# Cross attention on one core: VectorE combines the rows of a later pair ahead of splitting the turned rows

## What was changed

In each turn of the loop at i = 2 and 3, VectorE's queue now has `ready(i + 4)` ahead of `low(i + 2)`. Nothing else is changed: the same instructions run on the same buffers with the same waits.

```diff
@@ -1572,10 +1572,10 @@
                     norm(i - 1)
                     if i + 1 < PB:
                         queries_low(i + 1)
+                    if 1 < i < PB - 4:
+                        ready(i + 4)
                     if i + 2 < PB:
                         low(i + 2)
-                    if 1 < i < PB - 4:
-                        ready(i + 4)
                     if i == PB - 5:
                         layer_norm(ph, PB - 2)
```

## What the kernel has to compute

```python
x = x + 0.5 * ffn(layernorm(x), ...)     # 16 experts, top 2, and a shared expert
x = x + attn(layernorm(x), ...)
x = x + 0.5 * ffn(layernorm(x), ...)

def attn(hidden_states, Wq, Wk, Wv, Wo, W1, b1, W2, b2):     # 16 heads of 16
    initial = hidden_states[:, :256]
    remaining = hidden_states[:, 256:]
    comp = relu(initial @ W1 + b1) @ W2 + b2
    comp = comp.reshape(B, 64, 4, D).mean(axis=2)
    remaining_out = cross_attn(remaining, comp, Wq, Wk, Wv, Wo)
    initial_out = causal_self_attn(initial, Wq, Wk, Wv, Wo)
    return concatenate([initial_out, remaining_out], axis=1)
```

## Where the time went without the edit

| what | value |
|---|---|
| median of 3 runs | 1702.52 us (1702.05 to 1706.81) |
| the profiled execution's own time | 1700.45 us |
| its span | 1698.4 us |
| PE, TensorE matmul | 1410.5 us busy (83%) |
| DVE, VectorE | 1064.4 us (63%) |
| POOL, GpSimd | 818.3 us (48%) |
| ACT, ScalarE | 617.2 us (36%) |
| mean granted TensorE clock | 0.927 of full speed |

### One profiled run, no edit

One profiled execution on the slowest core, in us unless ns is written; L12 is line 12 of the kernel. 1 busy time (PEld: TensorE's weight loads), 2 busy tenths in 40 slices (PEclk: granted clock), 3 DMA queues, 4 the chain that ended last, 5 costly groups with the idle time before them and its releaser, 6 DMA issues. The chain is left out here.

```text
span 1698.4 us, 35931 instructions
## 1 busy us (share of the span) xinstructions
PE 1410.5 (83%) x11410; PEld 1199.5 (71%) x11411; DVE 1064.4 (63%) x3383; ACT 617.2 (36%) x1254; POOL 818.3 (48%) x1032
## 2 busy tenths in 40 slices
PE   3989999999997988888898888899886649899660
PEld 3878888999995657766685567799764439699650
DVE  4587775854447776777767776344668666574433
ACT  2333333444444433343324432244442213244320
POOL 4437747566664300221085004866544535756746
PEclk9999999999999999999899998999988859999885
DMA  3653414566565212412133012355634551466765
GB/s 113 180 170 104 133 68 143 163 160 181 172 156 164 62 58 93 130 52 76 63 100 97 29 57 81 99 181 170 184 92 147 158 162 63 123 154 179 202 189 176
DMA packets 175222, 215.77 MB, mean 127 GB/s; under 512 B 18800, under 2 KB 156144, under 8 KB 175088
## 3 DMA queue, kind: packets, MB, share of 16 engines
q0 software_dynamic: 28416, 77.63, 18.1%
q1 hardware_dynamic: 100976, 92.32, 16.9%
q10 hardware_dynamic: 45696, 44.05, 7.6%
HBM read 119.56 MB, written 94.37 MB: 126 GB/s over the span
## 5 line engine op out<-in xcount | busy, mean ns | idle before, releaser
L784 POOL DMA_INDIRECT rows_and_results<-normalised_by_token,rows_of_slots x336 | 319.5, 951 | 178.2 <-PE bank L1621 110.2
L1395 DVE TENSOR_TENSOR rows_transposed_low<-bank,rows_transposed_high 128x512 fp32r<-128x512 f32 x168 | 116.0, 691 | 236.8 <-ACT rows_transposed_high L903 236.4
L726 POOL DMA_INDIRECT gathered_results<-slot_results,slot x128 | 123.1, 962 | 259.0 <-DVE combined_rows L1460 176.1
L1638 PE MATMUL bank<-expert_gate_up_high,rows_transposed_high 128*128 x672 | 204.5, 304 | 28.3 <-DVE rows_transposed_low L1395 27.4
L799 POOL TENSOR_SCALAR keys_high<-iota,place_in_page_of_choice 128x128 fp32r<-128x128 f32 x90 | 55.3, 614 | 281.1 <-issue 213.4
L1639 PE MATMUL bank<-expert_gate_up_low,rows_transposed_high 128*128 x672 | 189.7, 282 | 0.0
L1640 PE MATMUL bank<-expert_gate_up_high,rows_transposed_low 128*128 x672 | 189.6, 282 | 0.0
L1797 PE MATMUL bank<-expert_down,hidden_work 128*128 x672 | 177.7, 387 | 3.2 <-DVE hidden_work L1411 2.2
L1638 PE MATMUL bank<-rows_transposed_high,shared_gate_up_high 128*128 128x256 f32 x512 | 160.1, 313 | 0.9 <-DVE hidden_work L1127 0.9
L1639 PE MATMUL bank<-rows_transposed_low,shared_gate_up_high 128*128 128x256 f32 x512 | 153.8, 300 | 0.0
L1640 PE MATMUL bank<-rows_transposed_high,shared_gate_up_low 128*128 128x256 f32 x512 | 153.6, 300 | 0.0
(11 more groups left out here) (277 smaller groups left out, 3688.9 us busy)
## 6 DMA issues: line engine op xcount, KB each, us to landing
slot_results<-rows_and_results ACTq DMA_DIRECT2D x168, 256.0 KB
partial_sums<-rows_and_results SPq DMA_DIRECT2D x96, 256.0 KB, 2.2
rows_and_results<-partial_sums SPq DMA_DIRECT2D x72, 256.0 KB, 3.4
normalised_by_token<-normalised_rows SPq DMA_DIRECT2D x64, 256.0 KB, 3.1
rows_and_results<-in_L_attn_hidden_states SPq DMA_DIRECT2D x32, 256.0 KB, 3.2
normalised_rows<-partial_sums SPq DMA_DIRECT2D x24, 256.0 KB, 2.9
out<-normalised_rows SPq DMA_DIRECT2D x24, 256.0 KB, 2.6
rows_and_results<-normalised_by_token,rows_of_slots POOLq DMA_INDIRECT x336
```

The source lines that it names most:

```text
L726: gp.indirect_dma_start(into[:, t, k, :], None, ys[part], bass.IndirectOffsetOnAxis(ap=slot[:, b, k, 2 * i + t:2 * i + t + 1], axis=0))\
L784: gp.indirect_dma_start(rows[:, i % NS, t, :], None, norm_d[0:(part["batches"][-1] + 1) * S], bass.IndirectOffsetOnAxis(ap=listed[:, page: ...
L1395: dve.tensor_tensor(flat(xt_l[:, k]), bank[k][:], flat(xt_h[:, k]).bitcast(F32), ALU.subtract)\
L1638: pe.matmul(out_, lh, rh, start=first, stop=False)
```

## Expected

VectorE was taken to bound the loop in the two changed turns; 6.7 us from three phases and 2.01 us from the last make about 8.7 us, 1702.5 - 8.7 = 1693.8 us, range 1688.5 to 1699.5 us.

## On the chip

Run time stayed within half a per cent, down by 0.48%.

In 20 runs of each, the changed kernel took a median of 1698.1 us (1690.1 to 1707.8) and the kernel before 1708.0 us (1697.3 to 1717.8). The ratio is 0.9952, with a 95% interval of 0.9932 to 0.9972. Of 1708.0 us that is 8.2 us (4.8 to 11.6) against 8.7 forecast; the two medians differ by 9.9 us, which lies in that interval too. The time itself is 4.3 us above the 1693.8 of the prediction, since the kernel before stood at 1708.0 us in these runs and not at the 1702.5 us of its first three. The profiled execution took 1695.55 us.

What follows compares the result with a forecast made beforehand.

Steps and rivals of the forecast that it cites:

- The low part's delay is hidden: Changed turns: the low part, some 0.8 us later at about 586.3, stays behind TensorE's scores, which end at 586.87.
- First term: First changed turn, first three attention phases: maxima move from 587.80 to about 586.87; 0.8 us counted, not 1.59.
- Second term: Second changed turn, first three attention phases: scores are ready early, so VectorE's whole 1.43 us idle time comes off.
- 2.2 us a phase: First three attention phases: gain of the two changed turns together, 0.8 and 1.43 us; 6.7 us for three phases.
- 2.0 us from the last phase: Last attention phase: GpSimd's gathers leave the first turn next to nothing; the second can gain its idle 2.01 us.
- 6.7 us forecast for three phases: First three attention phases: total gain from the two changed turns, at 2.2 us a phase.

## Looking back

### Why the gain was right, and the time and the terms were not

**The main cause of the gain** is what the prediction named. In two turns of each of the first three attention phases VectorE sat idle for 1.4 to 1.6 us, waiting for ScalarE's copy of the high part, and did the combine and the statistics of a later pair only behind that; put ahead, they fill the idle time. A turn, taken from one start of VectorE's score maxima to the next, fell from 10.7 to 9.9 us and from 13.5 to 11.9 us in these two places, in all three phases: some 7.2 us in all. Changing the second turn alone left the first at 10.7 us and brought the second to 11.9.

**The low part's delay is hidden: right.** The forecast was that the low part, about 0.8 us later, would cost nothing, since TensorE asks for it only behind the scores. It ended as the scores began, 0.6 us before TensorE's output asked for it, and output followed the scores without a wait. Holding it back by 2.9 us more, behind the layer norm, gave 1697.2 us (ratio to the kernel before 0.9948, 0.9921 to 0.9974), no worse than the change.

**First term, 0.8 us in the first turn: right.** The turn went from 10.72 to 9.88 us, capped by the scores and by TensorE's queries, as argued; the whole idle time would have given 1.6.

**Second term, 1.43 us in the second turn, its whole idle time: nearly right,** 1.55 to 1.65 us in the three phases.

**What was missing: the turn behind them.** I counted 2.2 us a phase, from the two changed turns; the trace has 3.36, 3.39 and 2.49, since the turn behind them got shorter too. In the old order TensorE sat idle for 3.7 us until it could turn VectorE's maxima, its granted clock fell to 0.50 behind that, and the next turn took up to 11.3 us. With the idle time at 2.0 us it took 9.7 to 10.4. In the old order with TensorE's queries multiplied twice to fill part of the idle time, the turn took 10.3, 9.7 and 9.7 us too, at a clock of 0.83, 1.00 and 1.00, so it is the idle time and the clock behind it, and not VectorE's order, that set its length. The prediction put this at nothing. Over 15 phases with the old order in the second turn and 9 with the new one the mean gain is 0.5 us; the execution profiled before happened to have two long ones.

**What failed: 2.0 us from the last phase.** I charged the gathers (GpSimd fetches the final results one pair behind the other) against the first of its two turns and let the second keep the whole of VectorE's idle time, 2.0 us, as its gain. But the gathers pace both turns: together they took 32.03 us with the change and 31.97 before, and VectorE's saved time turned into waits of 2.8 and 1.6 us for gathers not landed. With the last phase alone changed they took 31.92 us. Without GpSimd's wait for each pair to land, the same two turns took 32.23 us in the old order and 27.29 with the change: 4.9 us of gain, which with the wait is not there.

The two errors are of opposite sign: 6.7 us forecast for three phases are 9.2 in the two traces, and 2.0 us for the last are none. By the ratio, 0.9952 (0.9932 to 0.9972), the gain is 8.2 us against 8.7. That the sum came so near is in part luck.

**What failed in the time: the level it was subtracted from.** I took the median of three runs, 1702.5 us, for the kernel before. In 20 runs it was 1708.0 us, and in later sets of 35, 18 and 17 runs 1706.6, 1706.0 and 1706.3. So the three runs lay 3.5 to 5.5 us low, about half of the whole gain. The forecast gain of 8.7 us taken off 1708.0 us is 1699.3 us, at the very end of the range (1688.5 to 1699.5), and the measured ratio gives 1699.8, past it. The median itself, 1698.1 us, lies near that end. A range around a time needs the spread of the kernel before, 1702.05 to 1706.81 in three runs alone, beside the doubt about the terms.

What stays open is whether the first turn's 0.8 us reach the end: with that turn changed alone, two sets of 12 runs gave ratios of 1.0011 (0.9985 to 1.0036) and 0.9996 (0.9972 to 1.0021), where 2.5 us would be 0.9985.

### What to carry to other kernels

Where an engine waits in order for a value, look for work behind the wait that needs nothing from it, and price the swap at the next thing that its consumer waits for, not at the idle time. In a phase that another engine paces, the saved time only moves into a wait: find the pace (here one pair of gathers at a time) before counting. A wait in which TensorE idles may cost its length and a slower clock behind it (here some 0.5 us a phase more).

### What the runs showed of the hardware

Where the executions spread was unexpected. The turn from i = 5, which no run changes, takes 9.87 to 9.91 us in the first three attention phases of all twelve traces. But the first attention phase's first low part starts anywhere from 525.9 to 540.6 us, behind token and expert phases that have the same work in every kernel. The windows view of the first 270 us, of the kernel before and then of the change without the landing wait:

```profile
0.00:270.00 270.00, 219.83 (x1516) 203.93 (x1518) 185.10 (x779) 85.95 (x173) 149.00 (x256) 0.96 0.41 128
```

```profile
0.00:270.00 270.00, 219.41 (x1455) 205.44 (x1457) 182.62 (x767) 83.78 (x169) 141.12 (x247) 0.92 0.39 121
```

At a granted clock of 0.92 in place of 0.96, fewer instructions are done in the same time, and that first low part starts at 540.6 us in place of 528.1. The twelve traces fall in this order: with a clock of 0.95 or 0.96 over the first 270 us it starts at 525.9 to 532.1 us, with 0.94 at 533.3 to 534.4, and with 0.92 at 538.9 to 540.6. The Trainium skill (TensorE: Matmul & The Clock Gate, "What's actually happening") says that the point where the clock changes differs between runs of one kernel. These stretches of the same work, at 0.92 to 0.96, agree with that. What sets it off in one run and not in another was not tried.
